# Causal masks of an attention block: the split between VectorE and the pair ScalarE and GpSimd, chunk by chunk

## The diff under test

In chunks 0 and 1 of a batch all stays. In chunks 2 and 3 DVE masks bank 0 alone, and ACT copies and POOL masks banks 1, 2 and 3. The counts that PE and POOL wait for follow from the new split.

```diff
+ON_DVE = (2, 2, 1, 1)
...
+        def on_dve(k):
+
+            return k // NC * sum(ON_DVE) + sum(ON_DVE[:k % NC])
+
+        def copied(k):
+
+            return HG * k - on_dve(k)
...
                 if begun(k, 1):
-                    pe.wait_ge(p_dve, 2 * k)
-                    pe.wait_ge(sc_copied, 2 * k)
+                    pe.wait_ge(p_dve, on_dve(k))
+                    pe.wait_ge(sc_copied, copied(k))
...
-                pe.wait_ge(p_dve, 8 * n + 2 * c + 2)
-                pe.wait_ge(p_pool, 8 * n + 2 * c + 2)
+                pe.wait_ge(p_dve, on_dve(4 * n + c + 1))
+                pe.wait_ge(p_pool, copied(4 * n + c + 1))
...
-                for i in (2, 3):
+                for i in range(ON_DVE[c], HG):
                     act.wait_ge(sc_ready, 16 * n + 4 * c + i + 1)
...
-                for i in (0, 1):
+                for i in range(ON_DVE[c]):
                     if i == 0 and 4 * n + c > 1:
                         dve.wait_ge(pv_done, 4 * n + c - 1)
...
-                pool.wait_ge(sc_copied, 8 * n + 2 * c + i - 1)
+                pool.wait_ge(sc_copied, copied(4 * n + c) + i - ON_DVE[c] + 1)
...
+            def masks(n, c):
+                for i in range(ON_DVE[c], HG):
+                    mask(n, c, i)
...
-                    mask(n, 2, 2)
-                    mask(n, 2, 3)
+                    masks(n, 2)
```

More of the change, by code:

```diff
@@ L719, in _ @@
             step(B - 1, {2: lambda: tile_T(0), 3: lambda: (logits(0), turn_logits(0))})
-            pe.wait_ge(p_dve, 2 * NC * B)
-            pe.wait_ge(sc_copied, 2 * NC * B)
+            pe.wait_ge(p_dve, on_dve(NC * B))
+            pe.wait_ge(sc_copied, copied(NC * B))
             pe.wait_ge(w_lo[0], 1)
@@ L1318, in step @@
                 if now:
-                    mask(n, 0, 2)
-                    mask(n, 0, 3)
+                    masks(n, 0)
                 if farther:
@@ L1325, in step @@
                 if now:
-                    mask(n, 1, 2)
-                    mask(n, 1, 3)
+                    masks(n, 1)
                 beside(1, extra)
@@ L1332, in step @@
                 if now:
-                    mask(n, 2, 2)
-                    mask(n, 2, 3)
+                    masks(n, 2)
                 beside(2, extra)
                 if now:
-                    mask(n, 3, 2)
-                    mask(n, 3, 3)
+                    masks(n, 3)
                 beside(3, extra)
```

## What the kernel has to compute

```python
q, k, v = (to_heads(q), to_heads(k), to_heads(v))          # 16 heads of 8
q, k = _rope_xpos(q, k, Tx)
mask = _decay_mask(Tx)                                      # causal, gamma ** (t - s)
scores = jnp.einsum('bhtd,bhsd->bhts', q, k) * HEAD_DIM ** (-0.5)
scores = scores * mask[None]
y = jnp.einsum('bhts,bhsd->bhtd', scores, v)
...
out = jax.nn.silu(x @ w_gated.T) * yn                       # yn: group norm of y
return out @ w_proj.T
```

## Baseline

| | |
|---|---|
| median of 3 runs | 770.0 us |
| profiled execution: its time, its span | 770.67 us, 768.7 us |
| PE busy | 724.5 us (94%) |
| DVE busy | 626.7 us (82%) |
| ACT busy | 436.3 us (57%) |
| POOL busy | 353.2 us (46%) |
| DVE masks (L1025), 128x512 | 681 ns each between 80 and 250 us |
| ACT copies of scores (L808), 128x512 | 595 ns each in the same stretch |
| POOL masks (L1296), x64 | 87.1 us, 1382 ns each |

### One profiled run, no edit

The page is one execution under the profiler, slowest core; times in us unless marked ns, Lnnn a source line. Parts: engine busy times, 40 slices in busy tenths (PEclk is TensorE's granted clock), DMA queues, the critical chain, the costliest instruction groups (busy, mean ns, idle before and its releaser), DMA issues.

```text
span 768.7 us, 15037 instructions
## 1 busy us (share of the span) xinstructions
PE 724.5 (94%) x5148; PEld 576.9 (75%) x5148; DVE 626.7 (82%) x1372; ACT 436.3 (57%) x861; POOL 353.2 (46%) x343
## 2 busy tenths in 40 slices
PE   5699999896989999999999999999999999999996
PEld 3587777774768788788878877878788788878785
DVE  3478887887868889898989888987878697878776
ACT  1565554463646666766666656665565665656553
POOL 6376665678684256977765644441112020211200
PEclk7799999997999999999999999999999999999999
DMA  7333222250101010101011010101010101001050
GB/s 193 75 79 66 58 49 63 57 172 3 56 0 57 1 55 1 55 0 55 0 55 55 0 56 1 56 1 56 0 57 1 56 1 56 35 21 55 1 150 15
DMA packets 20217, 35.05 MB, mean 46 GB/s; under 512 B 3136, under 2 KB 12352, under 8 KB 17984
## 3 DMA queue, kind: packets, MB, share of 16 engines
q1 hardware_dynamic: 20160, 34.31, 14.9%
HBM read 27.88 MB, written 6.42 MB: 45 GB/s over the span
## 4 chain that ended last, share of the span: by engine, by line
PE 81%; POOL 6%; DVE 6%; issue 5%; ACT 1%; DMA 0%; DVEq 0%; POOLq 0%; ACTq 0%
PE bank L616 62%; PE bank L483 4%; PE bank L511 4%; PE bank L441 2%; PE bank L455 1%; PE bank L467 1%; PE bank L504 1%; DVE PR L1025 1%; DVE hf L1170 1%; POOL PR L1296 1%; DVE hlo L1175 1%; PE bank L647 1%; PE bank L492 1%; POOL rows L1367 1%; PE bank L588 1%
## 5 line engine op out<-in xcount | busy, mean ns | idle before, releaser
L922 ACT ACTIVATE sa<-bank 128x512 f32<-128x512 f32 x256 | 152.5, 596 | 200.8 <-PE bank L616 196.9
L1170 DVE TENSOR_TENSOR hf<-bank,sa 128x512 f32<-128x512 f32 x256 | 176.2, 688 | 87.7 <-PE bank L616 66.1
L1175 DVE TENSOR_TENSOR hlo<-hf,hhi 128x512 fp32r<-128x512 f32 x256 | 182.3, 712 | 0.0
L895 ACT ACTIVATE hhi<-hf 128x512 fp32r<-128x512 f32 x256 | 159.8, 624 | 10.4 <-DVE hf L1170 9.5
L616 PE MATMUL bank<-xhi,W1hi 128*128 128x512 f32 x256 | 109.1, 426 | 6.2 <-POOL xlo L1426 6.2
L1296 POOL TENSOR_TENSOR PR<-PR,CAUS 128x512 f32<-128x512 f32 x64 | 87.1, 1382 | 50.6 <-ACT PR L808 50.6
L616 PE MATMUL bank<-hhi,W2hi 128*128 128x512 f32 x256 | 100.9, 394 | 1.0 <-DVE hlo L1175 1.0
L616 PE MATMUL bank<-xhi,W3hi 128*128 128x512 f32 x256 | 101.4, 396 | 0.4 <-DVE hf L1170 0.3
L616 PE MATMUL bank<-xhi,W1lo 128*128 128x512 f32 x256 | 101.3, 396 | 0.0
L616 PE MATMUL bank<-xhi,W3lo 128*128 128x512 f32 x256 | 101.3, 396 | 0.0
L616 PE MATMUL bank<-xlo,W3hi 128*128 128x512 f32 x256 | 100.9, 394 | 0.0
(11 more groups left out here) (136 smaller groups left out, 1190.2 us busy)
## 6 DMA issues: line engine op xcount, KB each, us to landing
GB<-gate_rows SPq DMA_DIRECT2D x16, 1024.0 KB, 4.6
parts<-QKT SPq DMA_DIRECT2D x16, 256.0 KB, 2.4
ST<-parts SPq DMA_DIRECT2D x64, 64.0 KB
X<-x SPq DMA_DIRECT2D x8, 256.0 KB, 5.3
ST<-w SPq DMA_DIRECT2D x2, 1024.0 KB, 7.3
out<-X SPq DMA_DIRECT2D x8, 256.0 KB, 6.0
RP<-rope SPq DMA_DIRECT2D x1, 1024.0 KB, 5.5
gate_rows<-GS SPq DMA_DIRECT2D x16, 8.0 KB, 1.3
```

The lines of the kernel that those rows point to most:

```text
L895: nc.scalar.activation(hs[k % 4][0][:], hf[k % 2][:], ACT.Copy)\
L922: nc.scalar.activation(sa[k % 2][:], bank[k % 2][:], ACT.Silu)\
L1170: tt(hf[k % 2][:], bank[2 + k % 2][:], sa[k % 2][:], ALU.mult)\
L1175: tt(hs[k % 4][1][:], hf[k % 2][:], hs[k % 4][0][:].bitcast(F32), ALU.subtract)\
```

## Forecast, written ahead of the run

It took the attention stage as bound by a chain through PE with two DVE gaps, and by POOL in batch 7. Savings of 5.1 - 0.4 - 2.5 = 2.2 us gave 767.8 us, range 763 to 773 us.

## On the chip

The edit cost 0.93% of the run time.

The kernel with the change takes 776.88 us (4 runs), the kernel before 770.16 us beside it: ratio 1.0093, interval 1.0080 to 1.0106. It is slower by 6.7 us, where 2.2 us of gain were forecast. The profiled execution took 776.87 us, its span is 774.9 us.

What follows compares the result with a forecast made beforehand.

Steps and rivals of the forecast that it cites:

- batches 0 to 5, which were to gain 5.1 us: Attention stage, the six full batches: about 0.85 us saved in each, 5.1 us together.
- the two gaps in which PE waits for DVE: Chunks 2 and 3 of a batch: PE idles 0.77 and 1.05 us; one mask of about 0.64 us leaves each.
- both savings fit: Both mask savings are smaller than PE's idle times in chunks 2 and 3, so 1.28 us a batch is saved.
- the first gap: DVE's two masks of chunk 2 and the small state multiply, before the state product: PE idles 0.77 us, about 0.64 saved.
- the second gap: PE's 1.05 us wait before the next batch's scores, ended by DVE's masks of chunk 3: about 0.64 us saved.
- 0.85 us were to be won: Net saving expected in each of the six full batches of the attention stage: about 0.85 us.
- POOL's third masks of chunk 3 end 0.4 us after PE could take them: Chunk 3: first copy some 2.0 us after the scores begin, so three POOL masks end about 0.4 us late for PE.
- Batch 6 loses 0.4 us: Batch 6 has no rotation, so POOL is nearer the limit: no gain, about 0.4 us lost.
- Two more masks in POOL's queue cost 2.5 us in batch 7: Batch 7, where POOL itself is the chain: two more masks of 1.25 us join its queue, 2.5 us lost.
- the mixture only shifts: The mixture behind batch 7, PE at nine tenths and more: it should start later but keep its length.
- The other side that was named: POOL's late third masks in both chunks eat DVE's saving, stage end costs two 2.5 us masks: 774 us; slower, chance 0.29.

## Looking back

### Why the prediction was wrong

The prediction was 767.8 us, 2.2 us less than before; 776.88 us were measured against 770.16.

**The main cause.** In the steady batches (2 to 5) POOL's masks of chunk 2, the third above all, run into the group norm on DVE, and DVE operations with two inputs in SBUF wait for their end. Before, POOL is idle then, and the two one-column operations take 0.14 and 0.22 us; with the change they take 0.42 and 1.19 us, 1.25 us more in every steady batch, against 0.64 us that each mask taken off DVE gives; the second ends within 0.02 us of POOL's third mask. Moving one mask in chunk 2 alone gave 777.44 us, as large a loss as that of the change; moving one in chunk 3 alone 770.87 us, none. Adding to the kernel before a POOL multiply of a mask's size that nobody waits for gave 780.21 us. Leaving POOL's third masks out of the change gave 769.07 us.

So batches 0 to 5, which were to gain 5.1 us, lost 2.4 us: 7.5 of the 8.9 us between forecast and measurement. The largest single piece of the measured loss is another one, 2.69 us in batch 7, and it was forecast.

The trace of the kernel before had the price in it. In its batch 6, where POOL masks beside the group norm, the same one-column operation takes 1.19 us, and the rotation's add, 0.69 us in batch 0 with POOL idle, takes 1.3 to 1.4 us beside masks in the steady batches:

```profile
154.52 2.50 POOL L1296 TENSOR_TENSOR PR<-PR,CAUS 128x512 f32<-128x512 f32 x2 [0.22 <-ACT PR L808]
...
155.85 1.19 DVE L1057 SCALAR_TENSOR_TENSOR group<-group,GN 128x1 f32<-128x1 f32 x1
```

In the Trainium skill, the page "SBUF — State Buffer", section "Who interferes with whom", says that a VectorE instruction with two SBUF inputs contends with a GpSimd instruction that reads SBUF, not with one that only writes it, and that the later one blocks until the other is through. The traces agree on each point: 1.19 us for a one-column operation beside a mask, 0.69 us for a 128x512 add under a memset and 1.3 to 1.8 us for it beside masks, and DVE's masks, which read PSUM, at 0.68 us beside POOL's.

**The step that failed: the change takes 0.64 us out of each of the two gaps in which PE waits for DVE, and both savings fit.** In the first gap that held: from the start of the scores of chunk 2 to the state product it was 5.29 us before and is 4.65 us after. It failed at the second gap, ahead of the next batch's scores: it counted the mask that leaves DVE and took everything else on DVE at its old length. The group norm and the rotation's add grew by 1.50 us, and the stretch from the state product to the scores from 5.56 to 6.45 us. Per steady batch that is 0.25 us lost where 0.85 us were to be won. The saving was also counted for batch 0, which took 15.19 us before and after: PE has no wait for DVE's masks there that could shrink.

**POOL's third masks of chunk 3 end 0.4 us after PE could take them.** With the whole change PE never waited for them in the steady batches: at 129.08 it took the values product with no idle time, 1.1 us after POOL's last mask (127.98). DVE had made the scores late already. With the mask of chunk 3 moved alone, where DVE isn't late, the product came 0.28 us later, so the step was near enough by itself. It missed one place, the product of batch 0's chunk 3. With no earlier batch's work to do, PE comes to it 4.66 us after the chunk's scores, in the steady batches 6.66 us after them (44.77 to 49.43 and 120.49 to 127.15 before). With the change PE stood idle there for POOL and took the product 2.72 us into batch 1, before 1.54 us:

```profile
50.37 1.08 PE L521 MATMUL bank<-PR,VE 128*32 128x128 f32 x32 [1.13 <-POOL PR L1306]
```

These 1.18 us and the 0.25 us of a steady batch are batch 1's 1.43 us.

**Batch 6 loses 0.4 us.** It lost 1.38 us. Six POOL masks ran there without a pause (156.69 to 164.74), and the four group norm operations waited one after the other: 1.19, 1.19, 1.46 and 1.65 us, before 0.64, 1.19, 0.55 and 0.69. PE took the values product of chunk 2 0.50 us later, as it waited for POOL, and the output product behind it 0.88 us later still, as it waited for DVE's result. The forecast had the first of these and not the second: it looked for POOL as the limit and not for POOL as the one that stops DVE.

**Two more masks in POOL's queue cost 2.5 us in batch 7, and the mixture only shifts.** Both held: 2.69 us, and 585 us of span behind the mixture's first matmul with and without the change. With batch 7 split as before, that batch took 23.76 us again and the kernel 773.26 us.

**The other side that was named** was POOL finishing its third masks too late in both chunks, which eats DVE's whole saving, and two masks of 2.5 us at the end: 774 us, though 5 us on 770.0 are 775. The size was nearer, the mechanism not, in the steady batches: there DVE waits, and a POOL operation that reads nothing costs less though POOL is equally busy. With a memset in place of each third mask the steady batches took 19.04 us against 19.68 us.

What stays open is how DVE's own saving could be had. With POOL's third masks left out it was worth 0.32 us a steady batch and not 1.28: POOL's other masks began 0.45 us later behind the scores, and three operations of DVE beside them took 0.9 us more. No run moved these masks back to test it.

### What to carry to other kernels

When work moves from VectorE to GpSimd, the price is not only GpSimd's time: list the VectorE operations with both inputs in SBUF that will run beside it, and add to each what is left of the GpSimd instruction that it meets. The trace of the kernel before may hold such a meeting, as it did here: compare the durations of one line with GpSimd busy and idle. A one-column operation on the critical path can cost as much as a whole GpSimd tile, and the idle time of GpSimd that looks free may be what keeps such operations short. Compare busy times after such a move: an engine that gave work away and is busier than before may be waiting inside its instructions.

### What the runs showed of the hardware

- The wait stands inside the waiting operation's duration and not in the idle time before it: DVE's busy time rose by 3.8 us with 16 masks fewer, 9.5 us of work.
- Where GpSimd ran mask behind mask, the VectorE operations beside it ended with or after the mask that they met. In the changed kernel's batch 6 GpSimd's first two masks end at 157.96 and 159.18, and the two one-column operations at 157.97 and 159.20. The six masks take 8.05 us, 0.55 us more than six of 1.25, and the fifth alone 1.72, so GpSimd waits too:

```profile
156.69 8.05 POOL L1306 TENSOR_TENSOR PR<-PR,CAUS 128x512 f32<-128x512 f32 x6 [0.18 <-ACT PR L818]
156.78 1.19 DVE L1066 TENSOR_TENSOR group<-group,GN 128x1 f32<-128x1 f32 x1
...
158.01 1.19 DVE L1067 SCALAR_TENSOR_TENSOR group<-group,GN 128x1 f32<-128x1 f32 x1
...
159.23 1.46 DVE L1070 TENSOR_SCALAR og<-Ysb,group 128x512 f32<-128x512 f32 x1
...
160.72 1.65 DVE L1071 TENSOR_TENSOR og<-og,SG 128x512 f32<-128x512 f32 x1
```

- The third of these DVE operations, the group norm's scaling, has only one input of a tensor's size (the others are one number per partition) and waited too: L1070 takes 0.55 us where POOL is idle and 1.46 us here.
- Who begins first decides who waits. W1lo on POOL, the low part of a 128x2048 weight, took 4.70 us when it came first, and the group norm's multiply on DVE beside it 4.89 us instead of 0.69; with the like W3lo on DVE 0.24 us ahead of it (the run with the memset), W1lo took 6.56 us.
